# A fused decoder layer on one core: earlier input loads, products of constants before 41 TensorE events, and new orders on all engines

### What does this kernel compute?

```python
def _layernorm(x, axis=-1, eps=1e-05): ...

# 1: causal self-attention with ALiBi, 16 heads of 8, 512 tokens
qkv = x @ W_qkv.T
scores = jnp.einsum('bhqd,bhkd->bhqk', q, k) * scale
scores = scores - slopes * rel
scores = jnp.where(causal_mask, jnp.finfo(scores.dtype).min, scores)
weights = jax.nn.softmax(scores, axis=-1)
x = _layernorm(x + out @ W_o.T)

# 2: cross-attention on 77 context tokens, 16 heads of 8
scores = jnp.einsum('bhqd,bhkd->bhqk', q, k) * scale
attn = jax.nn.softmax(scores, axis=-1)
x = _layernorm(x + ctx @ Wo.T + bo)

# 3: mixture of 8 experts, top 2, at most 256 tokens per expert and choice
logits = xf @ Wg
probs = jax.nn.softmax(logits, axis=-1)
vals, idx = jax.lax.top_k(probs, TOP_K)
for k in range(TOP_K):
    oh = jax.nn.one_hot(idx[:, k], E, dtype=jnp.int32)
    pos = jnp.cumsum(oh, axis=0) - 1 + counts[None, :]
    keep = (oh == 1) & (pos < CAPACITY)
    ...
for e in range(E):
    h = jax.nn.gelu(xf @ W1[e] + b1[e])
    ye = h @ W2[e] + b2[e]
    out = out + combine[:, e][:, None] * ye
x = _layernorm(x + out)
```

### What was edited?

The lists of all engines are replaced by others with the same events in another order. In the list of TensorE 41 events carry products of constants, 105 in all, where 6 events carried 17. The loads of the later batches of the transposed input no longer wait until the first parts have landed in the stack, and two of them stand first in the list of SyncE. The stage of the experts is not touched.

```diff
@@ -42,79 +42,78 @@
 
 
 ORDER_PE = """
-q:0@M k:0@0 v:0@1 U:0:0:0@0 U:0:0:1@1 U:0:0:2@2 U:0:0:3@0 U:0:0:4@1 U:0:1:0@2 U:0:1:1@0 U:0:1:2@1 M:0:0@M U:0:1:3@2 G:0@M q:1@M U:0:1:4@0
-U:0:2:0@1 k:1@M U:0:2:1@2 v:1@M U:0:2:2@0 E:0:0:0@1 q:2@M E:0:0:1@2 U:0:2:3@1 k:2@M M:0:1@0 U:0:2:4@2 E:0:0:2@0 PV:0:0:0@O U:0:3:0@1
...
-XE:0:1:3@0 U:3:3:2@1 PV:3:1:2 U:3:3:3@2 E:3:2:0@0 T:3:s:0@M U:3:3:4@1 XV:0:1:0@O XU:1:1:0@0 E:3:2:1@2 XV:0:1:1 E:3:2:2@1 XU:1:1:1@2
-E:3:2:3@0 PV:3:2:0@O M:3:3@M XE:1:0:0@1 XU:1:1:2@2 XE:1:0:1@0 T:0:x:1@M PV:3:2:1 XU:2:0:0@1 E:3:2:4@0 XU:2:0:1@2 O:0:x@M XE:1:0:2@1
-XU:2:0:2@0 PV:3:2:2 XM:1:1@M E:3:3:0@2 XU:2:1:0@1 E:3:3:1@0 P:0:x@M E:3:3:2@1 XU:2:1:1@2 E:3:3:3@0 PV:3:3:0 E:3:3:4@1 XE:1:0:3@2 PV:3:3:1
-XM:2:0@M PV:3:3:2 XU:2:1:2@0 X2:0@1 XV:1:0:0@O T:3:s:1@M XE:1:1:0@0 XV:1:0:1 O:3:s@M XE:1:1:1@0 XM:2:1@1 XE:1:1:2@2 P:3:s@M XE:1:1:3@0
-T:1:x:0@1*1 L:0@0 XV:1:1:0@O XV:1:1:1 X1:3@M XE:2:0:0@0 T:1:x:1@1 xq:3@M XE:2:0:1@0 O:1:x@1 XE:2:0:2@2 XE:2:0:3@0 P:1:x@M C:0@1 XV:2:0:0@O
-X2:1@M XE:2:1:0@0 XV:2:0:1 L:1@M XE:2:1:1@0 T:2:x:0@1 XE:2:1:2@2 XU:3:0:0@0 XU:3:0:1@1 XE:2:1:3@2 XU:3:0:2@0 XU:3:1:0@2 XV:2:1:0@O
-XU:3:1:1@1 XV:2:1:1 XU:3:1:2@0 XM:3:0@M*1 T:2:x:1@M O:2:x@M C:1@1 XE:3:0:0@2 P:2:x@M XE:3:0:1@0 XM:3:1@1 XE:3:0:2@2 X2:2@M XE:3:0:3@0 L:2@M
-XV:3:0:0@O XV:3:0:1 XE:3:1:0@0 XE:3:1:1@1 T:3:x:0@M XE:3:1:2@2 XE:3:1:3@0 C:2@M*5 XV:3:1:0@O*1 XV:3:1:1 T:3:x:1@M*3 O:3:x@M P:3:x@M X2:3@M L:3@M
-C:3@M*6
+q:0@M k:0@0 v:0@1 U:0:0:0@0*6 U:0:0:1@1 U:0:0:2@2 U:0:0:3@0 U:0:0:4@1 U:0:1:0@2 U:0:1:1@0 U:0:1:2@1 M:0:0@M U:0:1:3@2 U:0:1:4@0 q:1@M
+U:0:2:0@1 k:1@M U:0:2:1@2 E:0:0:0@0 v:1@M E:0:0:1@1 U:0:2:2@0 q:2@M U:0:2:3@1 E:0:0:2@2 U:0:2:4@0 PV:0:0:0@O M:0:1@M U:0:3:0@1 E:0:0:3@2
+U:0:3:1@0 k:2@M E:0:0:4@1 U:0:3:2@2 M:0:2@M PV:0:0:1 U:0:3:3@0 G:0@M U:0:3:4@1 E:0:1:0@2 v:2@M E:0:1:1@0 U:1:0:0@2 PV:0:0:2 E:0:1:2@1
...
+P:2:s@M E:3:0:3@2 PV:3:0:0@O M:3:1@0 U:3:2:3@1 XE:0:1:0@0 T:0:x:0@M XE:0:1:1@2 PV:3:0:1 E:3:0:4@0 U:3:2:4@1 XE:0:1:2@2 X1:2@M XU:1:0:0@0
+PV:3:0:2 XU:1:0:1@1 XE:0:1:3@2 xq:2@M XU:1:0:2@0 E:3:1:0@1 U:3:3:0@2 M:3:2@M E:3:1:1@0 E:3:1:2@1 U:3:3:1@2 XM:1:0@M E:3:1:3@0 PV:3:1:0
+U:3:3:2@1 E:3:1:4@2 PV:3:1:1 U:3:3:3@0 PV:3:1:2 U:3:3:4@1 E:3:2:0@2 XV:0:1:0@O E:3:2:1@0 XU:1:1:0@2 E:3:2:2@1 XV:0:1:1 M:3:3@M XU:1:1:1@0
+E:3:2:3@2 XU:1:1:2@1 T:3:s:0@M PV:3:2:0@O XE:1:0:0@0 E:3:2:4@1 XU:2:0:0@2 T:0:x:1@M XU:2:0:1@0 PV:3:2:1 E:3:3:0@1 PV:3:2:2 E:3:3:1@2
+XU:2:0:2@0 O:0:x@M E:3:3:2@1 XU:2:1:0@0 E:3:3:3@2 PV:3:3:0 E:3:3:4@0 XU:2:1:1@1 XM:2:0@M XE:1:0:1@2 PV:3:3:1 XM:1:1@0*2 PV:3:3:2 XE:1:0:2@1
+XU:2:1:2@0 XE:1:0:3@2 T:3:s:1@M*2 P:0:x@0*2 O:3:s@M*2 XV:1:0:0@O*3 P:3:s@M*2 XE:1:1:0@0 X2:0@1*2 XE:1:1:1@2 XV:1:0:1 L:0@0*2 XE:1:1:2@1 XM:2:1@M*2
+XE:1:1:3@2 T:1:x:0@0*2 X1:3@M*2 XV:1:1:0@O*3 xq:3@M*2 XV:1:1:1 XE:2:0:0@0 C:0@M T:1:x:1@1*2 XE:2:0:1@2 XE:2:0:2@0 XE:2:0:3@1 O:1:x@M*2 P:1:x@M*2
+XV:2:0:0@O*3 X2:1@M*2 XU:3:0:0@0*2 XE:2:1:0@1 XU:3:0:1@2 XV:2:0:1 XE:2:1:1@0 XU:3:0:2@1 L:1@M*2 XU:3:1:0@2*2 XE:2:1:2@0 XE:2:1:3@1 T:2:x:0@M*2
+XU:3:1:1@0 XU:3:1:2@2 XV:2:1:0@O*3 XM:3:0@0*2 XV:2:1:1 T:2:x:1@0*3 XM:3:1@1*2 XE:3:0:0@1*1 O:2:x@M*2 C:1@0 XE:3:0:1@2 XE:3:0:2@1 P:2:x@M*2 XE:3:0:3@0
+X2:2@M*2 XV:3:0:0@O*3 L:2@M*2 XE:3:1:0@0 XV:3:0:1 XE:3:1:1@1 XE:3:1:2@0 T:3:x:0@M*2 XE:3:1:3@2 XV:3:1:0@O*8 XV:3:1:1 C:2@M T:3:x:1@0*2 O:3:x@M*6 P:3:x@M*2
+X2:3@M*2 L:3@M*2 C:3@M*6
 """
 
 ORDER_ACT = """
...
 
 ORDER_SP = """
-fq:0:0 fk:0:0 fq:0:4 fq:0:1 fq:0:3 fk:0:3 later LX:1 xrows LX:2 d:0:0 rows LX:3 fq:1:0 fq:1:2 fq:1:1 d:0:1 fk:1:1 fk:1:2 fk:1:0 consts
-clear:0 d:0:2 tok:0 clear:1 clear:2 d:0:3 fxk:0:0 clear:3 fxk:0:2 fxk:0:1 d:1:0 clear:4 fq:2:0 fq:2:1 fk:2:2 d:1:1 clear:5 fk:2:1 fq:2:2
-fk:2:0 d:1:2 clear:6 tok:1 clear:7 d:1:3 d:2:0 fq:3:2 fk:3:2 fq:3:0 fq:3:1 fk:3:0 d:2:1 fk:3:1 fx:0:0 d:2:2 fx:0:1 fx:0:2 tok:2 d:2:3 d:3:0
-xd:0:0 W1:0 W1:1 d:3:1 fx:1:0 fx:1:1 W1:2 fx:1:2 tok:3 W1:3 xd:0:1 W1:4 d:3:2 W1:5 xd:1:0 W1:6 fx:2:0 fx:2:1 fx:2:2 fz:2 W1:7 d:3:3 xd:1:1
-W2:0 xd:2:0 x2o:0 W2:1 xd:2:1 W2:2 fz:3 W2:3 W2:4 fx:3:0 fx:3:2 W2:5 W2:6 x2o:1 W2:7 xd:3:0:0 xd:3:1:0 x2o:2 x2o:3
+LX:1 LX:2 fq:0:0 fk:0:0 fq:0:1 fq:0:4 fq:0:3 fk:0:3 later xrows d:0:0 rows fq:1:0 LX:3 fq:1:1 fk:1:0 fq:1:2 fk:1:1 d:0:1 fk:1:2 tok:0 consts
+d:0:2 clear:0 clear:1 d:0:3 clear:2 d:1:0 clear:3 fk:2:1 fk:2:0 fq:2:1 d:1:1 fq:2:0 fk:2:2 fq:2:2 fxk:0:1 fxk:0:0 fxk:0:2 d:1:2 clear:4
+tok:1 clear:5 clear:6 d:1:3 clear:7 fx:0:0 d:2:0 fx:0:1 fx:0:2 fk:3:1 fq:3:1 fq:3:2 fk:3:0 fk:3:2 d:2:1 fq:3:0 d:2:2 tok:2 xd:0:0 d:2:3
+fx:1:0 d:3:0 W1:0 fx:1:2 fx:1:1 xd:0:1 W1:1 W1:2 d:3:1 tok:3 W1:3 fz:2 W1:4 fx:2:0 d:3:2 W1:5 fx:2:1 fx:2:2 xd:1:0 W1:6 d:3:3 W1:7 W2:0
+xd:1:1 xd:2:0 W2:1 W2:2 x2o:0 fz:3 xd:2:1 W2:3 fx:3:0 W2:4 fx:3:2 W2:5 W2:6 x2o:1 W2:7 xd:3:0:0 xd:3:1:0 x2o:2 x2o:3
 """
 
 BUFFERS = "012MO"
@@ -426,10 +425,6 @@
                 if name in ("fq", "fk"):
                     fill(sp, name, b, what[2])
                 if name == "LX":
-
-                    if b == 1:
-                        sp.wait_ge(first_in, FIRST_IN)
-                        sp.wait_ge(stack_in[0], stack_total(0))
                     sp.dma_start(x_t[:, b * S:(b + 1) * S], a["x_t"][:, b * S:(b + 1) * S]).then_inc(xt_in[b], 16)
                 if name == "rows":
 
```

More of the change, by code:

```diff
@@ L44 @@
 ORDER_PE = """
-q:0@M k:0@0 v:0@1 U:0:0:0@0 U:0:0:1@1 U:0:0:2@2 U:0:0:3@0 U:0:0:4@1 U:0:1:0@2 U:0:1:1@0 U:0:1:2@1 M:0:0@M U:0:1:3@2 G:0@M q:1@M U:0:1:4@0
-U:0:2:0@1 k:1@M U:0:2:1@2 v:1@M U:0:2:2@0 E:0:0:0@1 q:2@M E:0:0:1@2 U:0:2:3@1 k:2@M M:0:1@0 U:0:2:4@2 E:0:0:2@0 PV:0:0:0@O U:0:3:0@1
-E:0:0:3@0 U:0:3:1@2 q:3@M E:0:0:4@0 U:0:3:2@1 E:0:1:0@2 PV:0:0:1 U:0:3:3@0 M:0:2@1 E:0:1:1@2 PV:0:0:2 U:0:3:4@1 E:0:1:2@0 U:1:0:0@2 PV:0:1:0
-E:0:1:3@0 U:1:0:1@1 U:1:0:2@2 E:0:1:4@0 PV:0:1:1 U:1:0:3@1 PV:0:1:2 vx:0@0 E:0:2:0@1 U:1:0:4@2 k:3@M M:0:3@0 E:0:2:1@1 U:1:1:0@2 xk:0@M
@@ L49 @@
[L49 to L60, removed]
@@ L61 @@
-U:3:2:4@2 XM:0:1@M E:3:0:2@1 PV:3:0:0@O E:3:0:3@0 X1:2@M XU:1:0:0@1 E:3:0:4@2 XU:1:0:1@0 PV:3:0:1 E:3:1:0@1 PV:3:0:2 E:3:1:1@0 M:3:2@M
-XU:1:0:2@2 E:3:1:2@1 T:0:x:0@M XE:0:1:0@2 PV:3:1:0 XE:0:1:1@0 XM:1:0@M U:3:3:0@1 E:3:1:3@2 xq:2@M XE:0:1:2@0 U:3:3:1@1 E:3:1:4@2 PV:3:1:1
-XE:0:1:3@0 U:3:3:2@1 PV:3:1:2 U:3:3:3@2 E:3:2:0@0 T:3:s:0@M U:3:3:4@1 XV:0:1:0@O XU:1:1:0@0 E:3:2:1@2 XV:0:1:1 E:3:2:2@1 XU:1:1:1@2
-E:3:2:3@0 PV:3:2:0@O M:3:3@M XE:1:0:0@1 XU:1:1:2@2 XE:1:0:1@0 T:0:x:1@M PV:3:2:1 XU:2:0:0@1 E:3:2:4@0 XU:2:0:1@2 O:0:x@M XE:1:0:2@1
@@ new lines @@
+U:0:3:1@0 k:2@M E:0:0:4@1 U:0:3:2@2 M:0:2@M PV:0:0:1 U:0:3:3@0 G:0@M U:0:3:4@1 E:0:1:0@2 v:2@M E:0:1:1@0 U:1:0:0@2 PV:0:0:2 E:0:1:2@1
+U:1:0:1@0 E:0:1:3@2 PV:0:1:0 E:0:1:4@0 U:1:0:2@1 E:0:2:0@2 PV:0:1:1 U:1:0:3@0 M:0:3@1 E:0:2:1@2 PV:0:1:2 U:1:0:4@1 E:0:2:2@0 U:1:1:0@2
+PV:0:2:0@O E:0:2:3@0 U:1:1:1@1 E:0:2:4@2 U:1:1:2@0 PV:0:2:1 M:1:0@1 E:0:3:0@2 U:1:1:3@0 E:0:3:1@1 PV:0:2:2 E:0:3:2@2 U:1:1:4@0 E:0:3:3@1
+PV:0:3:0 E:0:3:4@2 U:1:2:0@0 E:1:0:0@1 PV:0:3:1 U:1:2:1@2 PV:0:3:2 T:0:s:0@0 E:1:0:1@1 M:1:1@M U:1:2:2@2 xk:0@M E:1:0:2@0 U:1:2:3@1
@@ new lines @@
+PV:1:0:0@O E:1:0:3@0 U:1:2:4@2 T:0:s:1@M U:1:3:0@1 E:1:0:4@0 PV:1:0:1 O:0:s@M U:1:3:1@0 M:1:2@1 E:1:1:0@2 PV:1:0:2 U:1:3:2@1 E:1:1:1@0
+P:0:s@M U:1:3:3@2 E:1:1:2@0 PV:1:1:0 U:1:3:4@1 E:1:1:3@0 q:3@M E:1:1:4@2 PV:1:1:1 U:2:0:0@0 E:1:2:0@2 k:3@M U:2:0:1@1 PV:1:1:2 E:1:2:1@0
+M:1:3@M U:2:0:2@2 X1:0@M E:1:2:2@1 U:2:0:3@0 PV:1:2:0@O U:2:0:4@1 E:1:2:3@2 U:2:1:0@0 xq:0@M T:1:s:0@1 E:1:2:4@2 U:2:1:1@0 PV:1:2:1 M:2:0@M
+E:1:3:0@1 U:2:1:2@0 PV:1:2:2 U:2:1:3@2 E:1:3:1@1 vx:0@M E:1:3:2@0 U:2:1:4@1 E:1:3:3@2 PV:1:3:0 U:2:2:0@0 E:1:3:4@1 U:2:2:1@2 PV:1:3:1
@@ new lines @@
+E:2:0:0@0 PV:1:3:2 U:2:2:2@1 M:2:1@M E:2:0:1@2 U:2:2:3@0 T:1:s:1@M E:2:0:2@1 U:2:2:4@2 PV:2:0:0@O E:2:0:3@0 U:2:3:0@1 v:3@M XU:0:0:0@0
+E:2:0:4@2 U:2:3:1@1 PV:2:0:1 M:2:2@M XU:0:0:1@0 U:2:3:2@2 E:2:1:0@1 PV:2:0:2 XU:0:0:2@0 O:1:s@M U:2:3:3@1 E:2:1:1@2 P:1:s@M E:2:1:2@0
+U:2:3:4@1 E:2:1:3@2 PV:2:1:0 E:2:1:4@0 XM:0:0@M U:3:0:0@2 PV:2:1:1 E:2:2:0@0 PV:2:1:2 U:3:0:1@1 M:2:3@M E:2:2:1@2 U:3:0:2@0 T:2:s:0@M
+U:3:0:3@1 E:2:2:2@2 PV:2:2:0@O E:2:2:3@0 XU:0:1:0@2 X1:1@M E:2:2:4@1 XU:0:1:1@0 PV:2:2:1 XU:0:1:2@2 E:2:3:0@1 PV:2:2:2 E:2:3:1@0 U:3:0:4@2
@@ new lines @@
+E:2:3:2@1 xq:1@M XE:0:0:0@0 U:3:1:0@2 E:2:3:3@1 PV:2:3:0 M:3:0@M XE:0:0:1@0 U:3:1:1@2 E:2:3:4@1 PV:2:3:1 XE:0:0:2@0 U:3:1:2@2 PV:2:3:2
+XM:0:1@M XE:0:0:3@0 U:3:1:3@1 T:2:s:1@M U:3:1:4@2 XV:0:0:0@O E:3:0:0@0 U:3:2:0@1 XV:0:0:1 E:3:0:1@0 U:3:2:1@2 O:2:s@M U:3:2:2@1 E:3:0:2@0
+P:2:s@M E:3:0:3@2 PV:3:0:0@O M:3:1@0 U:3:2:3@1 XE:0:1:0@0 T:0:x:0@M XE:0:1:1@2 PV:3:0:1 E:3:0:4@0 U:3:2:4@1 XE:0:1:2@2 X1:2@M XU:1:0:0@0
+PV:3:0:2 XU:1:0:1@1 XE:0:1:3@2 xq:2@M XU:1:0:2@0 E:3:1:0@1 U:3:3:0@2 M:3:2@M E:3:1:1@0 E:3:1:2@1 U:3:3:1@2 XM:1:0@M E:3:1:3@0 PV:3:1:0
@@ L72 @@
+X2:3@M*2 L:3@M*2 C:3@M*6
 """
 ORDER_ACT = """
[L75 to L86, removed]
+qh:0 kh:0 qm:0 vc:0 km:0 fq:0:2 fk:0:1 fk:0:2 fk:0:5 fq:0:5 fk:0:4 Mc:0:0 qc:1 kc:1 e:0:0:0 vc:1 e:0:0:1 qc:2 e:0:0:2 Mc:0:1 e:0:0:3 kc:2
@@ new lines @@
+e:0:0:4 Mc:0:2 Gc:0 e:0:1:0 e:0:1:1 e:0:1:2 e:0:1:3 e:0:1:4 e:0:2:0 Mc:0:3 e:0:2:1 t:0:s:0 e:0:2:2 e:0:2:3 e:0:2:4 Mc:1:0 e:0:3:0 e:0:3:1
```

(22 more changed lines are left out.)

13 lines of the change are left out of this document (8 added, 5 removed).

### What does the profiler show before the change?

One profiled execution on the slowest core, in us unless ns is written; L12 is line 12 of the kernel. 1 busy time (PEld: TensorE's weight loads), 2 busy tenths in 40 slices (PEclk: granted clock), 3 DMA queues, 4 the chain that ended last, 5 costly groups with the idle time before them and its releaser, 6 DMA issues.

```text
span 318.7 us, 7894 instructions
## 1 busy us (share of the span) xinstructions
PE 257.4 (81%) x3099; PEld 147.8 (46%) x3099; DVE 212.7 (67%) x540; ACT 166.0 (52%) x245; POOL 133.9 (42%) x230
## 2 busy tenths in 40 slices
PE   6268999999989999999999997987686049999100
...
DVE  1297788878977998897588489466756504554173
ACT  2201766677668577778978754424712003444024
...
PEclk9776999999999999999999998556988759999755
...
DMA packets 32502, 32.01 MB, mean 100 GB/s; under 512 B 8761, under 2 KB 26986, under 8 KB 32208
## 3 DMA queue, kind: packets, MB, share of 16 engines
...
...
## 4 chain that ended last, share of the span: by engine, by line
PE 64%; DVE 11%; DMA 6%; SPq 6%; issue 5%; ACT 4%; POOL 2%; POOLq 0%; ACTq 0%; DVEq 0%
PE p_d L521 29%; PE p_out L521 18%; PE p_m L521 11%; SPq L397 3%; PE p_m L673 2%; SPq L393 2%; ACT probs L828 1%; DMA stack<-parts_k 1%; PE p_m L681 1%; DMA w_qkv<-in_w_qkv_t 1%; DMA x_t<-in_x_t 1%; SPq L443 1%; DMA probs_x<-y_d 1%; DVE fin_stats L1175 1%; ACT probs_x L839 1%
## 5 line engine op out<-in xcount | busy, mean ns | idle before, releaser
L828 ACT ACTIVATE probs<-p_d 128x1024 f32<-128x1024 f32 x80 | 80.6, 1027 | 27.5 <-PE p_d L521 27.1
L521 PE MATMUL p_d<-stack 64*128 64x384 bf16 (+3 forms) x512 | 68.1, 308 | 9.8 <-DMA stack<-parts_q 6.0
L521 PE MATMUL p_d<-c_bf 64*128 64x64 bf16 (+2 forms) x1043 | 62.7, 213 | 10.1 <-DMA slots_d<-pay,slot 10.1
L521 PEld LDWEIGHTS p_d<-c_bf 64*128 64x128 bf16 (+1 forms) x1043 | 49.2, 97 | 27.9 <-issue 15.2
L1067 DVE TENSOR_REDUCE negmax<-p_d 128x2 f32<-128x1024 f32 x32 | 38.4, 1221 | 12.4 <-PE p_d L521 12.1
L521 PE MATMUL p_out<-probs,v_s 128*32 128x256 f32 (+3 forms) x512 | 44.4, 442 | 0.1
L521 PEld LDWEIGHTS p_d<-stack 64*128 64x128 bf16 x512 | 25.5, 96 | 40.1 <-issue 14.8
L1278 POOL DMA_INDIRECT slots_d<-pay,slot x32 | 31.6, 986 | 17.5 <-issue 7.8
L1069 DVE TENSOR_REDUCE negmax<-p_d 128x2 f32<-128x768 f32 x32 | 30.6, 955 | 7.7 <-PE p_d L521 7.7
L839 ACT ACTIVATE probs_x<-p_d 77x1024 f32<-77x1024 f32 x32 | 32.1, 1023 | 5.9 <-PE p_d L521 5.8
L883 ACT ACTIVATE probs<-p_d,b 128x256 f32<-128x256 f32 x32 | 13.1, 471 | 34.4 <-PE p_d L521 34.4
...
## 6 DMA issues: line engine op xcount, KB each, us to landing
...
```

Source lines behind the costliest of these rows:

```text
L521: return nc.tensor.matmul(dst, lhs, rhs, start=start, stop=stop)
L828: nc.scalar.activation(probs["s"][:, g % 2, u, :], two_banks(("E", b, g, u))[:].rearrange("p e n -> p (e n)"), ACT.Exp, scale=SCALE).then_ ...
```

### How fast was the old version?

| | before |
|---|---|
| time, median of 3 | 320.79 us (319.83 to 321.52) |
| time of the profiled execution | 320.56 us |
| span in the profile | 318.7 us |
| PE busy | 257.4 us (81%) |
| DVE busy | 212.7 us (67%) |
| ACT busy | 166.0 us (52%) |
| POOL busy | 133.9 us (42%) |

### What was expected?

It took TensorE as full from 40 to 184 us, then a chain through small products and VectorE at a low TensorE clock. 320.8 - 2 (start) - 3 (products) was given as about 315.5 us, range 308 to 323 us.

### What happened to the run time?

Faster: a run takes 1.4% less time than it did.

On the first chip the changed kernel took 315.61 us in the median of 4 runs (314.70 to 317.79), against 320.46 us for the kernel before (4 runs, 319.83 to 321.52): a ratio of 0.9855, with an interval of 0.9812 to 0.9898. The profiled execution took 316.13 us, with a span of 314.3 us.

What follows compares the result with a forecast made beforehand.

Steps and rivals of the forecast that it cites:

- 2 (start): At the start, removing most of the wait for the next batch's load and about 1 us of the first: 2 us gained.
- 3 (products): Behind 184 us, products of constants hold TensorE's clock: up to 7 us gained, 4 us of delay, 3 us left.
- another order of the same work: From 40 to 184 us TensorE has no slack, so reordering can gain or lose only about 1 us there.
- up to 7 us of gain: If the clock holds from about 192 to 222 us, some 18 us of TensorE's chain work become about 11 us.
- 4 us of delay: On the chain, two products before an event whose input is ready delay it by 0.5 us; 4 us counted.
- the products lie mostly in waits: The 88 further products' TensorE time was to fall mostly in waits for VectorE, with 4 us of delay on the chain.
- the 24 to 40 us of the forecast: TensorE's time for 88 more products, at 0.27 us each at a high clock or 0.46 us at the low one.
- The rival that the forecast named for a slower kernel: Clock stays 0.50 despite the products: about 10 us on the chain, about 328 us; slower by over 0.5% had 0.15.
- about 1 us off the first wait: At the start, about 1 us of TensorE's 6.05 us wait for the first parts removed, within the 2 us gain.

### Why the total came out right and its parts did not

The forecast was 315.5 us, and the kernel took 315.61 us. That is luck: two errors cancelled, a gain that was left out and a cost that was written as a gain. The sum itself, 320.8 - 2 (start) - 3 (products), is 315.8 us and not 315.5.

**The main cause is the new order of the events, which the forecast left out of its sum.** It argued that TensorE is busy for 31.89 of 32 us in the long stretch of self-attention, so that another order of the same work can gain or lose only about 1 us. Measured, the orders are worth 4.9 us: with 105 products of constants and late loads in both, the old orders took 322.61 us (321.82 to 323.18) and the new ones 317.69 us (316.94 to 319.67). The orders alone, with nothing else changed, took 314.33 us against 319.49 us. The step that failed is the one from "TensorE is full" to "its order does not matter". The end of this kernel hangs on one batch, the last: its projections, its normalisation, its cross-attention and its routing follow one another up to the last scatter of tokens to the experts. A full engine can spend its time on the last batch first or on other batches. With the output projection of the last batch's self-attention moved back behind six events of earlier batches, and no work added, the kernel took 318.74 us instead of 315.44 us (on another chip), and its last scatter came 3.1 us later. That run moved the projection by 4.3 us, where the old orders had it 2.7 us later, so by estimate this place explains about 1.9 us of the 4.9 us. The rest is not traced to single events; 1.9 us of the gain are there by the last row maximum of the self-attention (159.79 instead of 161.66 us), and 1.4 us already at the first exponential (32.02 instead of 33.42 us).

**The products of constants cost 3 to 5 us; the forecast counted a gain of 3 us.** The mechanism was right as far as the clock goes: the granted clock was 1.00 from 192 to 230 us where it had been 0.50 from about 197 to 220 us. What was wrong was the sum, up to 7 us of gain less 4 us of delay, and in it the step that the products lie mostly in waits. On the old orders the 88 further products made 322.61 us of 319.36 us, on the new ones 315.44 us of 311.12 us: 3.2 and 4.3 us in the medians, 5.4 and 3.9 us by the ratios to the kernel before. They take 88 x 0.215 = 18.9 us of TensorE at the full clock, less than the 24 to 40 us of the forecast. Six of them stand in TensorE's first wait, for the first parts of q and k. Thirteen stand ahead of the output projection of the last batch, where TensorE is full and its clock is 1.00 even without them: they are pure delay, and this stretch takes 22.12 us with them and 19.76 us without. The other 69 (14.8 us) stand between this projection and the last batch's router. There TensorE was idle for 9.5 us without them and for 5.5 us with them, so only 4.0 us of them fell into waits. The clock gave back less than the rest: without them it was 0.90 in the mean of 53.8 us, which is about 11 us at half speed and can hold back at most 5 to 6 us of work, an estimate. The stretch took 58.5 us with them and 53.8 us without. The rival that the forecast named for a slower kernel, that the clock stays low in spite of the products (320.8 + 10 - 2 = 328.8 us, written as 328), did not happen; the products cost with the clock held.

**The start was forecast at 2 us, and the early loads gained 2.4 us.** That is most of what the start gave: with the two loads back behind the constants and the wait, the kernel took 317.69 us, against 315.23 us of a kernel that differs from it only in them and in six products. With the loads late TensorE waited 1.40 us for the load at 25.5 us, and the first exponential started at 32.02 us instead of 29.10 us. With 17 products in both kernels the gain of the loads is 3.2 us in the medians and nothing by the ratios, so its size is less sure there. The forecast also counted about 1 us off the first wait, for the parts; the first scores started 0.4 us earlier. The six products in this wait did nothing that can be measured: 315.23 us without them. From 16 to 24 us VectorE is busy without a gap with the row maxima, and TensorE's clock is half for most of it in either kernel.

The parts can be followed along a second path, measured on another chip: from the kernel before (319.49 us) the orders alone give 314.33 us, the early loads 311.12 us and the products 315.44 us, which is -5.2, -3.2 and +4.3 us. The first path put the products first, on the old orders, then the new orders, then the early loads: +3.2, -4.9 and -2.4 us. The signs agree, and the sizes agree within about 1 us. The size of the whole gain is less sure than its sign: the ratio was 0.9855 (0.9812 to 0.9898) on the first chip and 0.9959 (0.9925 to 0.9993) on the second, where some runs of the kernel before were as short as 315.05 us.
